# The third graph layer aggregates before it multiplies by its weights, in a four-layer graph kernel on eight cores

## The diff under test

The change does the following.

- L3 sums the scaled ReLU values over the adjacency first, and multiplies the sums by the weights afterwards (`output_weights` for `output_turn`). The turns, transforms and their copies ahead of the sum are gone.
- L3's bias becomes the bias times `sq`, the node's normalised row sum. This comes out of one more column (column 128) in L2's neighbour product. GpSimd adds it to the residual (`biased`), and the output is the maximum of that plus the product and of the residual alone.
- L2's gamma and beta move into its weights. The normalised features sum to zero over a node, so the last feature is replaced by the constant 1, and a 128 x 128 matrix `fold` turns both weight matrices into `wn` and `ws` (`fold_weights`). `layer2_scale` normalises in one instruction, and `xg` is gone.
- The row of constants is loaded in three parts instead of one.
- ScalarE copies all four sums for the output in order, without a ReLU between; the copies of the last two second-layer sums stand ahead of `relu3(0)`.

The diff, cut to its core; the calls of `turn3` and `transform3` are also gone between the products of the third sum, `db` and `wsum` with their semaphores too, and `fold_weights` is called in the step s == 2 of TensorE's pipeline, after `second`:

```diff
+                pe.wait_ge(l2_in, 16)
+                for i in range(2):
+                    last = mm(acc2[0][:, i:i + 1], gb_row[:, i * D:(i + 1) * D], ones[0:1, 0:1], start=True, stop=True)
+                last.then_inc(gb_mm, 1)
...
+            def fold_weights():
+                pe.wait_ge(fold_done, 1)
+                mm(acc2[1][:, P:P + D], fold[:, :], wneigh, start=True, stop=True)
+                mm(acc2[1][:, P + D:P + 2 * D], fold[:, :], wneigh, start=True, stop=False)
+                mm(acc2[1][:, P + D:P + 2 * D], fold[:, :], wself, start=False, stop=True).then_inc(fold_mm, 1)
...
-                    last = mm(blk(pair_bank[q], i), blk(xnT, 2 * q + i), wsum[:, :], start=True, stop=True)
+                    last = mm(blk(pair_bank[q], i), blk(xnT, 2 * q + i), ws[:, :], start=True, stop=True)
...
             def neighbour_part(q):
                 pe.wait_ge(nb_copied, q + 1)
                 pe.wait_ge(p1_copied, q + 1)
                 for i in range(2):
-                    last = mm(blk(pair_bank[q], 2 + i), blk(nbT, 2 * q + i), wneigh, start=True, stop=True)
+                    last = mm(pair_bank[q][:, i * PQ:(i + 1) * PQ], blk(nbT, 2 * q + i), wn[:, :], start=True, stop=True)
                 last.then_inc(p2_mm, 1)
-            def turn3(q):
-                pe.wait_ge(r3_done, q + 1)
-                for i in range(2):
-                    last = nc.tensor.transpose(blk(pair_bank[q], i), blk(r3, 2 * q + i), ident[:, :])
-                last.then_inc(r3T_mm, 1)
...
-            def transform3(q):
-                pe.wait_ge(r3T_copied, q + 1)
-                for i in range(2):
-                    last = mm(blk(pair_bank[q], 2 + i), blk(r3T, 2 * q + i), w3, start=True, stop=True)
-                last.then_inc(w3_mm, 1)
...
-            def output_turn(q):
+            def output_weights(q):
                 pe.wait_ge(oT_copied, q + 1)
                 for i in range(2):
-                    last = nc.tensor.transpose(blk(out_bank[q], i), blk(oT, 2 * q + i), ident[:, :])
+                    last = mm(blk(out_bank[q], i), blk(oT, 2 * q + i), w3, start=True, stop=True)
                 last.then_inc(o_mm, 1)
...
-            turn3(0)
             neighbour_part(2)
-            transform3(0)
             neighbour_part(3)
-            turn3(1)
-            transform3(1)
...
             def v3_high(q):
-                act.wait_ge(v3_done, q + 1)
-                a(two(v3H, q), two(v3, q), ACT.Copy).then_inc(v3_hi, 1)
-            def output_relu(q):
-                act.wait_ge(o_mm, q + 1)
-                for i in range(2):
-                    k = 2 * q + i
-                    last = a(blk(o, k), blk(out_bank[q], i), ACT.Relu, scale=s_in[:, k:k + 1])
-                last.then_inc(o_relu, 1)
+                act.wait_ge(rd_done, q + 1)
+                act.wait_ge(r3_done, q + 1)
+                for k in (2 * q, 2 * q + 1):
+                    last = a(blk(v3H, k), blk(r3, k), ACT.Copy, scale=rd3[:, k:k + 1])
+                last.then_inc(v3_hi, 1)
...
             softplus_log(1)
-            relu3(0)
             nb_copy(2)
             nb_copy(3)
-            r3T_copy(0)
+            relu3(0)
+            v3_high(0)
             relu3(1)
+            v3_high(1)
...
+            for q in range(NQ):
                 oT_copy(q)
-            output_relu(2)
-            oT_copy(3)
...
+            v.memset(by_block(xn[:, :])[:, :, D - 1:], 1.0).then_inc(col_set, 1)
...
-                v.scalar_tensor_tensor(blk(xg, k), blk(r2, k), mv2b[:, k, 0:1], gam, ALU.subtract, ALU.mult).then_inc(xg_done, 1)
...
             def layer2_scale(k):
                 dve.wait_ge(ln2_pow, k + 1)
-                dve.wait_ge(xg_done, k + 1)
-                v.scalar_tensor_tensor(blk(xn, k), blk(xg, k), rs2[:, k:k + 1], bet, ALU.mult, ALU.add).then_inc(xn_done, 1)
+                v.tensor_scalar(blk(xn, k)[:, 0:D - 1], blk(r2, k)[:, 0:D - 1], mv2b[:, k, 0:1], rs2[:, k:k + 1],
+                                ALU.subtract, ALU.mult).then_inc(xn_done, 1)
...
-            v.tensor_tensor(wsum[:, :], wself, wneigh, ALU.add).then_inc(wsum_done, 1)
+            dve.wait_ge(gb_mm, 1)
+            v.tensor_copy(gb[:, :], acc2[0][:, 0:2]).then_inc(gb_done, 1)
+            v.tensor_copy(wn[:, D:], ident[:, D - 1:])
+            dve.wait_ge(gb_done, 1)
+            v.tensor_scalar(fold[:, 0:D - 1], ident[:, 0:D - 1], ident[:, D - 1:], gamma, ALU.subtract, ALU.mult)
+            v.tensor_copy(fold[:, D - 1:], beta).then_inc(fold_done, 1)
...
+                    dve.wait_ge(fold_mm, 1)
+                    v.tensor_copy(wn[:, 0:D], acc2[1][:, P:P + D])
+                    v.tensor_copy(ws[:, :], acc2[1][:, P + D:P + 2 * D]).then_inc(ws_done, 1)
...
+                c = slice(2 * q, 2 * q + 2)
+                v.tensor_tensor(sq[:, c], pair_bank[q][:, 0:2 * PQ].rearrange("p (i d) -> p i d", d=PQ)[:, :, D], s_in[:, c],
+                                ALU.mult).then_inc(sq_done, 1)
...
-            def layer3_value(q):
-                dve.wait_ge(w3_mm, q + 1)
-                dve.wait_ge(rd_done, q + 1)
-                if q == 0:
-                    dve.wait_ge(db_done, 1)
+            def v3_low(q):
+                dve.wait_ge(v3_hi, q + 1)
+                for k in (2 * q, 2 * q + 1):
+                    last = v.scalar_tensor_tensor(blk(v3L, k), blk(r3, k), rd3[:, k:k + 1], blk(v3H, k).bitcast(F32),
+                                                  ALU.mult, ALU.subtract)
+                last.then_inc(v3_lo, 1)
+            def output_scale(q):
+                dve.wait_ge(o_mm, q + 1)
+                dve.wait_ge(resid_done, q + 1)
                 for i in range(2):
                     k = 2 * q + i
-                    last = v.scalar_tensor_tensor(blk(v3, k), blk(pair_bank[q], 2 + i), rd3[:, k:k + 1], blk(db, k),
+                    last = v.scalar_tensor_tensor(blk(o, k), blk(out_bank[q], i), s_in[:, k:k + 1], blk(resid, k),
                                                   ALU.mult, ALU.add)
-                last.then_inc(v3_done, 1)
-            def v3_low(q):
-                dve.wait_ge(v3_hi, q + 1)
-                v.tensor_tensor(two(v3L, q), two(v3, q), two(v3H, q).bitcast(F32), ALU.subtract).then_inc(v3_lo, 1)
-            def output_scale(q):
-                dve.wait_ge(o_mm, q + 1)
-                c = slice(2 * q, 2 * q + 2)
-                v.scalar_tensor_tensor(by_block(two(o, q)), by_block(two(out_bank[q], 0)), 0.0, along(s_in[:, c], D),
-                                       ALU.max, ALU.mult).then_inc(o_done, 1)
+                last.then_inc(o_done, 1)
             def output(q):
-                if q == 2:
-                    dve.wait_ge(o_relu, 1)
-                else:
-                    dve.wait_ge(o_done, min(q, 2) + 1)
-                v.tensor_tensor(two(o, q), two(o, q), two(x2, q), ALU.add).then_inc(x3_done, 1)
...
             norm3(1)
+            v3_low(0)
             pre_activation(2)
-            layer3_value(0)
             plus_relu(2)
+            v3_low(1)
...
-            output_scale(0)
-            output_scale(1)
-            output(0)
-            output(1)
-            output(2)
-            output_scale(3)
-            output(3)
+            for q in range(NQ):
+                output_scale(q)
+                output(q)
...
-            pool.wait_ge(w_in, 32)
-            gp.tensor_tensor(by_block(db[:, :]), over(b3bc, NB), along(s_in, D), ALU.mult).then_inc(db_done, 1)
-            for q in range(NQ):
+            def scale3(q):
                 c = slice(2 * q, 2 * q + 2)
                 pool.wait_ge(ln3_var, q + 1)
                 pw(rs3[:, c], ve3[:, c], 2).then_inc(ln3_pow, 1)
                 pool.wait_ge(ln3_pow, q + 1)
                 gp.tensor_tensor(rd3[:, c], rs3[:, c], s_in[:, c], ALU.mult).then_inc(rd_done, 1)
+            def biased(q):
+                pool.wait_ge(sq_done, q + 1)
+                pool.wait_ge(x2_done, q + 1)
+                for k in (2 * q, 2 * q + 1):
+                    gp.tensor_tensor(blk(resid, k), b3bc, sq[:, k:k + 1].broadcast_to([P, D]), ALU.mult).then_inc(biased_done, 1)
+                pool.wait_ge(biased_done, 2 * q + 2)
+                gp.tensor_tensor(two(resid, q), two(resid, q), two(x2, q), ALU.add).then_inc(resid_done, 1)
+            scale3(0)
+            scale3(1)
+            pool.wait_ge(l3_in, 16)
+            biased(0)
+            biased(1)
+            scale3(2)
+            scale3(3)
+            biased(2)
+            biased(3)
```

More of the change, by code:

```diff
@@ L66, in build @@
         out_bank = [acc2[1], hid[0], hid[1], turn]
+        PQ = D + 1
         sum3 = [acc1[0][:, 0:PAIR], acc1[0][:, PAIR:HALF], acc1[1][:, 0:PAIR], acc2[0][:, 0:PAIR]]
@@ L74, in build @@
         aggH, aggL = sb("aggH", [P, N], F32R), sb("aggL", [P, N], F32R)
-        r2, xg, xn, xnT = sb("r2", [P, N]), sb("xg", [P, N]), sb("xn", [P, N]), sb("xnT", [P, N])
+        r2, xn, xnT = sb("r2", [P, N]), sb("xn", [P, N]), sb("xnT", [P, N])
```

(128 more changed lines are left out.)

## The computation

```python
h = relu(layernorm(x)); x = x + L0(h)                       # first 25 nodes
h = relu(layernorm(x)); x = x + L1(h)
    # agg = eps*h + adj @ h ; silu(rmsnorm(agg @ W1 + b1) * w) @ W2 + b2
h = relu(layernorm(x)); x = x + L2(h)
    # xn = (h - mean) * rsqrt(var + 1e-5) * gamma + beta
    # s_out, s_in = rsqrt of column and row sums of adj, 0 where a sum is 0
    # softplus(xn @ W_self + (I - s_out*adj*s_in) @ xn @ W_neigh)
h = relu(layernorm(x)); x = x + L3(h)
    # relu((s_in*adj*s_in) @ (h @ W.T + b))
```

## The kernel as it stood

| what | before |
|---|---|
| time, median of 3 runs | 106.4 us (105.53 to 106.63) |
| time of the profiled execution | 106.74 us |
| span of the slowest core in it | 104.6 us (all cores 100.3 to 104.6) |
| TensorE (PE) busy | 92.6 us, 89% |
| VectorE (DVE) busy | 75.1 us, 72% |
| ScalarE (ACT) busy | 52.5 us, 50% |
| GpSimd (POOL) busy | 28.2 us, 27% |
| chain that ended last | PE 57%, DVE 25%, issue 8%, ACT 6%, POOL 2% |

### Its profile

The page is one execution under the profiler, slowest core; times in us unless marked ns, Lnnn a source line. Parts: engine busy times, 40 slices in busy tenths (PEclk is TensorE's granted clock), DMA queues, the critical chain, the costliest instruction groups (busy, mean ns, idle before and its releaser), DMA issues.

```text
span 104.6 us, 1554 instructions; the slowest of 8 cores (100.3 to 104.6 us)
## 1 busy us (share of the span) xinstructions
PE 92.6 (89%) x479; PEld 71.2 (68%) x479; DVE 75.1 (72%) x252; ACT 52.5 (50%) x122; POOL 28.2 (27%) x43
## 2 busy tenths in 40 slices
PE   4999999999999977969488799999979789999950
PEld 3684579885785435659366688888848569998930
DVE  5372470808697899996999999999846989643170
ACT  3254009996000942661644778647436988631330
POOL 0052030000005000896834434422620340610000
PEclk9999955559999999999999999999999999999999
DMA  2989999998300000000000000000000000000033
GB/s 73 257 250 314 334 295 325 355 313 228 138 1 0 0 0 0 0 0 0 3 0 6 0 0 0 3 0 0 0 0 6 0 0 0 0 0 6 0 100 101
DMA packets 4237, 8.13 MB, mean 78 GB/s; under 512 B 356, under 2 KB 2532, under 8 KB 4230
## 3 DMA queue, kind: packets, MB, share of 16 engines
q1 hardware_dynamic: 4084, 7.97, 25.1%
q10 hardware_dynamic: 146, 0.07, 0.3%
HBM read 7.51 MB, written 0.52 MB: 77 GB/s over the span
## 4 chain that ended last, share of the span: by engine, by line
PE 57%; DVE 25%; issue 8%; ACT 6%; POOL 2%; DVEq 0%
PE turn L223 7%; PE acc L230 5%; PE acc L227 5%; PE acc L228 5%; PE mlp L342 5%; PE acc L237 4%; PE hid L285 4%; DVE rowsum L709 3%; PE turn L295 3%; DVE adjL L698 3%; DVE xn L882 2%; PE acc L252 2%; DVE u L899 2%; POOL rs L1057 2%; PE acc L323 2%
## 5 line engine op out<-in xcount | busy, mean ns | idle before, releaser
L227 PE MATMUL acc<-adjH,v2H 128*128 128x512 f32 (+1 forms) x46 | 17.7, 385 | 0.6 <-ACT v2H L536 0.5
L230 PE MATMUL acc<-adjH,v2L 128*128 128x512 f32 (+1 forms) x46 | 16.4, 356 | 0.4 <-DVE v2L L886 0.4
L228 PE MATMUL acc<-adjL,v2H 128*128 128x512 f32 (+1 forms) x46 | 16.3, 354 | 0.0
L1057 POOL TENSOR_TENSOR rs<-ve,power 128x2 f32<-128x2 f32 (+3 forms) x7 | 6.5, 929 | 34.0 <-DVE ve L723 22.7
L530 ACT ACTIVATE h<-x,sh,rs 128x128 f32<-128x128 f32 x8 | 3.4, 484 | 16.5 <-DVE sh L730 16.5
L223 PE MATMUL turn<-still 128*128 128x512 f32 x25 | 10.1, 563 | 1.5 <-DVE still L738 1.5
L342 PE MATMUL mlp<-weights,sT 128*128 128x128 f32 x64 | 8.8, 281 | 1.9 <-DVE x L921 1.9
L342 PEld LDWEIGHTS mlp<-weights,sT 128*128 128x128 f32 x64 | 7.8, 191 | 3.9 <-issue 1.8
L227 PEld LDWEIGHTS acc<-adjH,v2H 128*128 128x128 f32 x46 | 8.7, 189 | 2.3 <-ACT v2H L536 1.2
L230 PEld LDWEIGHTS acc<-adjH,v2L 128*128 128x128 f32 x46 | 8.7, 188 | 2.1 <-DVE v2L L886 0.8
L237 PE MATMUL acc<-raw,h 128*128 128x512 f32 x20 | 10.0, 633 | 0.0
(11 more groups left out here) (189 smaller groups left out, 198.0 us busy)
## 6 DMA issues: line engine op xcount, KB each, us to landing
raw<-in_adjT SPq DMA_DIRECT2D x8, 512.0 KB, 12.6
w<-in_w SPq DMA_DIRECT2D x2, 640.0 KB, 8.6
rows<-in_rows SPq DMA_DIRECT2D x1, 512.0 KB, 14.2
out<-w SPq DMA_DIRECT2D x4, 128.0 KB, 2.1
weights<-in_weights SPq DMA_DIRECT2D x1, 448.0 KB, 16.6
x<-in_x SPq DMA_DIRECT2D x1, 256.0 KB, 9.2
w<-in_L_gnn_W SPq DMA_DIRECT2D x1, 256.0 KB
x<-in_x SPq DMA_DIRECT2D x1, 192.0 KB, 4.0
```

The costliest lines, as they stand in the source:

```text
L227: mm(dst, sH, mH, start=start, stop=False)
L228: mm(dst, sH, mL, start=False, stop=False)
L230: return mm(dst, sL, mH, start=False, stop=stop)
L1057: return gp.tensor_tensor(dst, src, power[0:dst.shape[0], 0:n], ALU.pow)
```

## A guess before measuring

From about 59 us TensorE was taken to carry the chain of waits. Gains of 1.0, 1.5 and 1.4 us, less 1.0 for output products and 1.0 for the stall, gave 1.9 us off 106.4: 104.5 us, range 102.9 to 106.2.

## On the chip

The edit saved 0.6% of the run time.

The changed kernel takes 105.68 us (median of 20 runs, 104.88 to 105.89), the kernel before 106.41 us in the same runs. The ratio is 0.994, with a 95% interval of 0.9921 to 0.996: faster by 0.73 us by the medians, or 0.6% by the ratio. Some executions of every kernel here show a lower clock on the cores of one die and take longer; the ratios leave them out.

A forecast was written before the change was run, and what follows sets the result against it.

The forecast's parts named there:

- GpSimd's multiply of the bias goes away, and about 1.0 us comes back: Last second-layer normalisation: without L1094's 1.90 us multiply beside it, TensorE regains about 1.0 of 1.6 us.
- the third sum starts some 1.5 us sooner beside the first gain: Before the third sum: ScalarE makes values straight from the ReLU, so the sum starts some 1.5 us sooner.
- turns and transforms inside the sum, 1.4 us, go too: Inside the third sum: TensorE's turns and transforms of the values disappear, 1.4 us off.
- GpSimd's new work makes TensorE wait in mid-sum, and half of that stall is certain, 1.0 us: Third sum: GpSimd's bias and residual work stalls VectorE, second-half values some 2 us late; half booked, 1.0 us lost.
- fold products and copies are mostly paid for by the eight multiplies that VectorE loses: Second-layer weight fold: its products and copies mostly offset by eight dropped VectorE multiplies; no term in the sum.
- four output products for transposes cost 1.0 us together with a dearer scale: Output stage: four float32 products replace transposes, 1.0 us lost together, the last with a dearer VectorE scale.
- The rival: Twelve GpSimd operations stall VectorE fully, last two pairs' softplus slips 4 us, not 1; 107.5 us; slower by over 1%: 0.10.

## Looking back

### Why the prediction was right in direction and wrong in size

The prediction was 104.5 us, 1.9 us faster; measured were 105.68 us and 0.73 us. The time lies in the range of 102.9 to 106.2, but the gain is under half of what was forecast. "The third sum" is the third layer's sum over the adjacency, and a value block is the 128 nodes' values that it takes in at a time, a high part and a low part.

**Main cause of the outcome.** The change wins time at two places and gives most of it back as 2.0 us of new waiting inside the third sum. Half of that is GpSimd's: its new bias and residual work lengthens VectorE instructions with two inputs in SBUF, and so the fifth value block comes late, and TensorE waits 1.34 us for it. With that work left out (and the third layer's bias with it), the wait is 0.33 us and the kernel takes 104.59 us instead of 105.68, 1.09 us less. The gain that stands comes from the same effect the other way round: with the removed multiply of 128 x 1024 elements put back on GpSimd the changed kernel takes 106.63 us, as much as the kernel before. With the multiply in both, the rest of the change nets to about nothing (ratio 1.0012, 0.9992 to 1.0032).

**Forecast: GpSimd's multiply of the bias goes away, and about 1.0 us comes back. Right.** The last normalisation went from 1.98 to 0.35 us; putting the multiply back made it 1.91 us and cost 0.95 us.

**Forecast: the third sum starts some 1.5 us sooner beside the first gain. Right in mechanism, low in size.** The start moved by 2.29 us in all (86.75 to 84.46), 0.95 of it the multiply. The rest, 1.34 us, is what is left after the fold took 0.6 us, so the shorter way from the ReLU to the sum brought about 1.9 us, an estimate from these numbers.

**Forecast: turns and transforms inside the sum, 1.4 us, go too. They went, but the sum did not become shorter.** From its first to its last product it took 13.33 us before. Less 1.42 us of turns and transforms, plus 0.69 us for three dearer output products, it should take 12.60; it takes 14.61. So 2.0 us of waiting came in.

**Forecast: GpSimd's new work makes TensorE wait in mid-sum, and half of that stall is certain, 1.0 us. The failed step.** The prediction saw the later values come some 2 us after TensorE wants them, put all of it down to GpSimd, and booked 1.0 us. The waiting that came is 2.0 us. GpSimd's part of it is what was booked: without the bias work the sum takes 13.55 us, 1.06 less. The other 0.95 us stood in no term. By the start times of the products without the bias work, about 0.5 us of it is lost ahead of the fifth block (a wait of 0.33 us shows there), 0.2 in the first block and 0.3 in the fifth, where TensorE waits for the low part. Once TensorE starts its sum sooner and has no turns in it, the chain of softplus, norm, power, scaled copy and low part is too long for it, GpSimd or not. The prediction took the values as ready except for the stall. VectorE's order is not the reason: with the third pair's pre-activation ahead of the first low parts the fifth block came only 0.21 us sooner. No run here shortens the chain itself, so what that would give is open. By the profiles VectorE ends 0.56 us sooner (101.63 us against 102.19) where the sum of the prediction has 1.9; of the 1.34 us between them 0.95 are this waiting, and the rest is spread over the start (0.2), the output (0.14) and GpSimd's part (0.06).

**Forecast: fold products and copies are mostly paid for by the eight multiplies that VectorE loses. Wrong.** Seven of the eight multiplies went from a stretch that TensorE paces; the fold's two copies, 0.27 and 0.20 us, and the making of its matrix, 0.31 us more than the old sum of the weights, stand on the stretch that VectorE paces. The one multiply that went from there brought 0.08 us. TensorE took over the chain at 59.39 us, 0.59 us later than before. With the fold left out it took over at 58.65 and the kernel took 104.96 us, 0.72 us less.

**Forecast: four output products for transposes cost 1.0 us together with a dearer scale. The durations were right, the worth was not.** Each pair costs 0.45 us instead of 0.22, the last 0.73 instead of 0.44. With the transposes back (and the weights of the third layer left out) the kernel took 105.26 us, only 0.42 us less, since VectorE's output work, 0.98 us a pair, then runs without a gap and sets the end.

**The rival: each of GpSimd's operations stalls VectorE in full, the softplus slips by 4 us, and the time is 107.5 us. It did not happen.** The stretched instructions on the way to the fifth block lost 0.62 and 0.38 us, and the pre-activations, which read one input from PSUM, were not touched (0.60 us for two beside GpSimd's work, 0.61 without).

### What to carry to other kernels

- An engine off the chain is not free: before moving elementwise work to GpSimd, look at what VectorE does in that stretch. Here 1.9 us of GpSimd work in the wrong place cost 0.95 us, and moving the new work later only moved the collision into the output stage (105.14 us, against 104.59 with the work left out).
- Savings and costs of one engine cancel only if they lie in the same paced stretch. Seven multiplies saved where TensorE sets the pace did not pay for two copies and a small matrix where VectorE does.
- When work between two stages is taken out, ask for each later block by what time it must now be there, and follow its whole chain back. With GpSimd's part gone, TensorE still waited 0.33 us for the same block, and lost 0.95 us in the whole sum.

### What the runs showed of the hardware

**GpSimd and VectorE exclude each other for some instructions.** A scalar-tensor-tensor of 128 x 128 with two SBUF inputs, 0.35 us alone, took 1.98 us beside GpSimd's tensor-tensor of 1.90 us. In the changed kernel two low parts took 1.23 us beside GpSimd's work and 0.61 without. The VectorE pre-activation, which reads one input from PSUM, kept its 0.60 us for two beside GpSimd's multiplies of 0.87 us for two. The Trainium skill, "SBUF — State Buffer", section "Who interferes with whom", says that a VectorE instruction with two SBUF inputs contends with a GpSimd instruction that reads SBUF. The same page of the Trainium skill, section "Summary: rules for kernel authors", says that the second of the two to issue blocks fully until the first has finished; the 1.98 us, begun 0.07 us after a GpSimd instruction of 1.90, agree.

**A tensor-scalar was stopped too.** The one-instruction normalisation reads one 128 x 127 tensor and two scalars per partition, all in SBUF. It takes 0.345 us in all eight blocks, and took 1.91 us beside the multiply put back. That it has one tensor input less than the old one did not protect it. Which of its reads collides, no run here shows.

**GpSimd is slowed as well.** Its addition of 128 x 256 takes 0.73 us in the other places, and 0.88 us at 85.75 us, where VectorE's residual step of two SBUF inputs had been under way since 85.61. That step, first to start, kept its 0.42 us.

**TensorE's clock does not explain these stretches.** On the profiled slowest core its granted clock is 1.00 from 47 to 59 us and from 79 to 92 us, in the kernel before and in the changed one.
